# Degree counting with one-hot matmuls in a four-layer graph network: one slot per 64x50 product, or two slots per 128x100 product

**Profiler page.** The page is one execution under the profiler, slowest core; times in us unless marked ns, Lnnn a source line. Parts: engine busy times, 40 slices in busy tenths (PEclk is TensorE's granted clock), DMA queues, the critical chain, the costliest instruction groups (busy, mean ns, idle before and its releaser), DMA issues. The chain is left out here.

```text
span 3708.8 us, 58302 instructions
## 1 busy us (share of the span) xinstructions
PE 2352.1 (63%) x22671; PEld 1990.6 (54%) x22783; DVE 2991.9 (81%) x2634; ACT 831.9 (22%) x678; POOL 2579.1 (70%) x2698
## 2 busy tenths in 40 slices
PE   8578888887477777777645455554554555666652
PEld 8577778776466667665333333333433444444442
DVE  6789999997699999994377777777755988988895
ACT  0011111111132232224422222232331111111111
POOL 2577777776677777773377777777736777777775
PEclk9989998997698988887777777777777888888886
DMA  2112222222233343344412222212232212212221
GB/s 49 33 51 67 59 58 59 66 59 56 61 102 98 91 104 95 91 107 150 185 51 59 51 59 51 59 52 58 59 134 69 59 51 59 59 51 59 59 59 43
DMA packets 134728, 263.11 MB, mean 71 GB/s; under 512 B 62981, under 2 KB 62981, under 8 KB 131381
## 3 DMA queue, kind: packets, MB, share of 16 engines
q1 hardware_dynamic: 46182, 173.10, 13.2%
q0 software_dynamic: 85344, 87.56, 12.4%
q10 hardware_dynamic: 3149, 1.71, 0.2%
HBM read 117.40 MB, written 144.26 MB: 71 GB/s over the span
## 5 line engine op out<-in xcount | busy, mean ns | idle before, releaser
L498 POOL DMA_INDIRECT got<-table,idx x2567 | 2441.4, 951 | 949.2 <-issue 773.9
L617 ACT COPY run<-msgT 128x1472 f32<-128x1472 f32 x136 | 377.4, 2775 | 973.1 <-DVE msgT L1173 973.0
L1074 DVE TENSOR_TENSOR ytiles<-psB,ytiles 128x3200 bf16<-128x3200 f16 x264 | 478.8, 1814 | 6.8 <-PE psB L730 1.7
L730 PE MATMUL psB<-hist_mem,ytiles 128*128 128x192 bf16 x3300 | 349.8, 272 | 208.9 <-DVE ytiles L1074 208.9
L835 PE MATMUL psA<-ytiles,hist_mem 128*128 128x128 bf16 x6600 | 456.3, 239 | 30.9 <-DVE ytiles L1090 30.9
L835 PEld LDWEIGHTS psA<-ytiles,hist_mem 128*128 128x128 bf16 x6600 | 445.7, 109 | 47.4 <-DVE ytiles L1090 31.4
L1173 DVE TENSOR_TENSOR_SCAN msgT<-psB,msgT 128x506 f32<-128x506 f32 (+1 forms) x408 | 451.3, 1161 | 4.8
L730 PEld LDWEIGHTS psB<-hist_mem,ytiles 128*128 128x128 bf16 x3300 | 313.6, 109 | 230.6 <-DVE ytiles L1074 200.4
L1122 DVE TENSOR_REDUCE got<-attr_mem 128x64 f32<-128x1024 f32 (+1 forms) x165 | 430.1, 2607 | 5.7
L807 PE MATMUL psB<-ident_h,src_c 128*128 128x128 f16 x165 | 30.8, 282 | 594.5 <-DVE ytiles L1090 396.6
L730 PE MATMUL psB<-parts,ytiles 128*128 128x192 bf16 x3300 | 349.5, 272 | 88.2 <-DVE ytiles L1074 88.2
(11 more groups left out here) (196 smaller groups left out, 3152.0 us busy)
## 6 DMA issues: line engine op xcount, KB each, us to landing
running_sums<-run SPq DMA_DIRECT2D x136, 736.0 KB
got<-table,idx POOLq DMA_INDIRECT x2567
table<-ytiles SPq DMA_DIRECT2D x25, 1024.0 KB, 3.9
attr_mem<-in_edge_attr_dram SPq DMA_DIRECT2D x68, 368.0 KB
table<-ytiles SPq DMA_DIRECT2D x25, 512.0 KB, 2.7
ends_sum<-running_sums,end_i POOLq DMA_INDIRECT x100, 2.5
table<-side SPq DMA_DIRECT2D x5, 160.0 KB, 2.2
table<-feats SPq DMA_DIRECT2D x5, 160.0 KB, 2.0
```

The costliest lines, as they stand in the source:

```text
L498: nc.gpsimd.indirect_dma_start(out=got[b][:, s * D:(s + 1) * D], out_offset=None, in_=tables[layer], in_offset=bass.IndirectOffsetOnAxis(a ...
L617: nc.scalar.copy(run[b][:, :].rearrange("p (t f) -> p f t", f=D), msgT[b][:, :, :]).then_inc(s_run[b], 1)
L730: last = nc.tensor.matmul(picked(pair_number(layer, b, j))[:, s, :, :].rearrange("p k f -> p (k f)"), hot_src[i % HOTS][:, c, :], table_pa ...
L1074: nc.vector.tensor_tensor(hot_src[i % HOTS], node_rows[:, i, :].unsqueeze(1) .broadcast_to([P, COLS, P]), ramp_src, ALU.is_equal).then_inc ...
```

**Old kernel.**

| | before |
|---|---|
| median of 3 runs | 3706.88 us (3705.62 to 3708.99) |
| span of the profiled execution | 3708.8 us |
| TensorE matmul, busy | 2352.1 us (63%) |
| TensorE weight load, busy | 1990.6 us (54%) |
| VectorE, busy | 2991.9 us (81%) |
| ScalarE, busy | 831.9 us (22%) |
| GpSimd, busy | 2579.1 us (70%) |
| DMA | 263.11 MB, mean 71 GB/s |

**Task.**

```python
in_deg  = segment_sum(ones, dst, num_segments=n)
out_deg = segment_sum(ones, src, num_segments=n)
d_in  = rsqrt(maximum(in_deg, 1.0))[:, None]
d_out = rsqrt(maximum(out_deg, 1.0))[:, None]
h = features * d_out                       # scaled before the gather of layer 0
m = h[src] * w[:, None]
agg = segment_sum(m, dst, num_segments=n)
h = agg * d_in
return h @ W.T + b                         # then layers 1 to 3, each with its own gather and segment sum
```

**Change tried.** The low one-hots are laid out as 12 pairs of slots (24 slots, the last one zero in the high one-hot), so that the two slots of a pair lie side by side for each of the 64 values. One matmul takes a pair: 128 weight columns (64 values by 2 slots) against 100 moving columns (50 values by 2 slots). Of its product only the entries whose two slot indices are equal are counts; a strided selection of the identity matrix adds the two matching halves when the degrees are spread over the partitions.

```diff
@@ -62,7 +62,8 @@
     AHEAD = {2: 1, 3: 2}
     PICKED_CHUNKS = 2 * PAIRS - 1
     PARAMS = 16 * 10
-    INITS = 8
+    INITS = 11
+    CP = C + 1
     INEXACT = dict(allow_small_or_imprecise_dtypes=True)
 
     Y = 3
...
@@ -128,14 +129,14 @@
         msgT = [sb(f"msgT{b}", [P, D, C]) for b in range(2)]
         run = [sb(f"run{b}", [P, C * D]) for b in range(2)]
 
-        HIST = (HALF + HC) * C
+        HIST = (HALF + HC) * CP
         hist_mem = sb("hist_mem", [P, 3 * HIST], bf16)
 
         def hist_low(n):
-            return hist_mem[:, n * HIST:n * HIST + HALF * C].rearrange("p (w t) -> p w t", t=C)
+            return hist_mem[:, n * HIST:n * HIST + HALF * CP].rearrange("p (k w s) -> p k w s", w=HALF, s=2)
 
         def hist_high(n):
-            return hist_mem[:, n * HIST + HALF * C:(n + 1) * HIST].rearrange("p (w t) -> p w t", t=C)
+            return hist_mem[:, n * HIST + HALF * CP:(n + 1) * HIST].rearrange("p (w t) -> p w t", t=CP)
 
         hot_lo, hot_hi = [hist_low(0), hist_low(1)], [hist_high(0), hist_high(1)]
         ramp_lo = hist_low(2)
...
@@ -116,7 +117,7 @@
-        src_lo, src_hi, dst_lo, dst_hi = (sb(n, [P, SLOTS], bf16) for n in ("src_lo", "src_hi", "dst_lo", "dst_hi"))
+        src_lo, src_hi, dst_lo, dst_hi = (sb(n, [P, SLOTS + 1], bf16) for n in ("src_lo", "src_hi", "dst_lo", "dst_hi"))
...
-        zero_b = sb("zero_b", [P, HALF], bf16)
+        zero_b = sb("zero_b", [P, P], bf16)
...
-        deg64 = sb("deg64", [HALF, HC])
+        pair_deg = sb("pair_deg", [P, HC, 2])
...
-        hist = psA[0:HALF, 3 * BANK:3 * BANK + HC]
+        hist = psA[:, 3 * BANK:3 * BANK + 2 * HC]
...
@@ -444,8 +445,9 @@
             made = [
                 nc.gpsimd.iota(ramp_f[:, :], pattern=[[1, P]], base=0, channel_multiplier=0, **INEXACT),
                 nc.gpsimd.iota(part_f[:, :], pattern=[[0, 1]], base=0, channel_multiplier=1, **INEXACT),
-                nc.gpsimd.iota(ramp_lo, pattern=[[1, HALF], [0, C]], base=0, channel_multiplier=0, **INEXACT),
-                nc.gpsimd.iota(ramp_hi, pattern=[[1, 2], [2, HCH], [0, C]], base=0, channel_multiplier=0,
+                nc.gpsimd.iota(ramp_lo, pattern=[[0, CP // 2], [1, HALF], [0, 2]], base=0, channel_multiplier=0,
+                               **INEXACT),
+                nc.gpsimd.iota(ramp_hi, pattern=[[1, 2], [2, HCH], [0, CP]], base=0, channel_multiplier=0,
                                **INEXACT),
                 nc.gpsimd.iota(carry_hot[:, :], pattern=[[1, NPAD]], base=0, channel_multiplier=0, **INEXACT),
                 nc.gpsimd.memset(ones[:, :], 1.0),
@@ -692,8 +694,9 @@
         def _(pe):
             def count(base, trip, b):
                 pe.wait_ge(s_hot[b], 2 * (base + trip) + 2)
-                for s in range(C):
-                    last = nc.tensor.matmul(hist, hot_lo[b][:, :, s], hot_hi[b][:, :, s],
+                for k in range(CP // 2):
+                    last = nc.tensor.matmul(hist, hot_lo[b][:, k, :, :].rearrange("p w s -> p (w s)"),
+                                            hot_hi[b][:, :, 2 * k:2 * k + 2],
                                             start=False, stop=False, skip_group_check=True)
                 last.then_inc(s_cnt[b], 1)
 
@@ -733,7 +736,7 @@
                         last.then_inc(s_mul, 1)
 
             def bound(start):
-                last = nc.tensor.matmul(hist, zero_b[:, :], zero_b[:, 0:HC], start=start, stop=not start,
+                last = nc.tensor.matmul(hist, zero_b[:, :], zero_b[:, 0:2 * HC], start=start, stop=not start,
                                         skip_group_check=True)
                 if not start:
                     last.then_inc(s_cnt64, 1)
@@ -741,8 +744,9 @@
             def spread_degrees(n):
                 pe.wait_ge(s_deg64, n)
                 for h in range(2):
-                    last = nc.tensor.matmul(deg_ps[h * HALF:(h + 1) * HALF, :], ident[0:HALF, 0:HALF],
-                                            deg64[:, h * HCH:(h + 1) * HCH], start=True, stop=True)
+                    for s in range(2):
+                        last = nc.tensor.matmul(deg_ps[h * HALF:(h + 1) * HALF, :], ident[:, s:P:2],
+                                                pair_deg[:, h * HCH:(h + 1) * HCH, s], start=(s == 0), stop=(s == 1))
                 last.then_inc(s_deg, 1)
 
             PARTS = 4
@@ -959,27 +963,30 @@
 
             for t, value in ((src_i[:, SLOTS:], 0), (rows2[:, SLOTS:], 0), (rows3[:, SLOTS:], 0),
                              (feats[:, COLS - 1, :], 0.0), (next_i[:, :], -1), (zero_b[:, :], 0.0),
+                             (hot_hi[0][:, :, C], 0.0), (hot_hi[1][:, :, C], 0.0), (src_lo[:, SLOTS:], 0.0),
                              (msgT[1][:, :, C - 1], 0.0), (zero_row[:, :], 0.0)):
                 nc.vector.memset(t, value).then_inc(s_init, 1)
 
 
             def split(nodes, lo, hi):
                 link(nc.vector.tensor_scalar(key_i[:, :], nodes, HALF - 1, None, ALU.bitwise_and))
-                link(nc.vector.tensor_copy(lo[:, :], key_i[:, :]))
+                link(nc.vector.tensor_copy(lo[:, 0:SLOTS], key_i[:, :]))
 
                 link(nc.vector.memset(lo[HALF:HALF + 1, 0:OVERLAP], -1.0))
                 link(nc.vector.tensor_scalar(key_i[:, :], nodes, HALF.bit_length() - 1, None,
                                              ALU.logical_shift_right))
-                link(nc.vector.tensor_copy(hi[:, :], key_i[:, :]))
+                link(nc.vector.tensor_copy(hi[:, 0:SLOTS], key_i[:, :]))
 
             def hot(base, trip, b, lo, hi):
                 if not (base == 0 and isinstance(trip, int) and trip == 0):
                     v.wait_ge(s_cnt[b], base + trip)
-                at = bass.ds(trip * (2 * C) + b * C, C)
-                for t, ramp, part, w in ((hot_lo, ramp_lo, lo, HALF), (hot_hi, ramp_hi, hi, HC)):
-                    nc.vector.tensor_tensor(t[b], ramp,
-                                            part[:, at].unsqueeze(1).broadcast_to([P, w, C]),
-                                            ALU.is_equal).then_inc(s_hot[b], 1)
+                low = lo[:, bass.ds(trip * (2 * C) + b * C, CP)].rearrange("p (k s) -> p k s", s=2)
+                high = hi[:, bass.ds(trip * (2 * C) + b * C, C)]
+                nc.vector.tensor_tensor(hot_lo[b], ramp_lo, low.unsqueeze(2).broadcast_to([P, CP // 2, HALF, 2]),
+                                        ALU.is_equal).then_inc(s_hot[b], 1)
+                nc.vector.tensor_tensor(hot_hi[b][:, :, 0:C], ramp_hi[:, :, 0:C],
+                                        high.unsqueeze(1).broadcast_to([P, HC, C]),
+                                        ALU.is_equal).then_inc(s_hot[b], 1)
 
             v.wait_ge(s_pool, 2)
             link(nc.vector.tensor_scalar(ident_b[:, :], ramp_f[:, :], part_f[:, 0:1], None, ALU.is_equal))
@@ -997,7 +1004,7 @@
                     hot(0, trip, b, src_lo, src_hi)
             link(nc.vector.tensor_scalar(src_c[:, :], src_i[:, 0:SLOTS], -float(CENTER), None, ALU.add))
             v.wait_ge(s_cnt64, 1)
-            nc.vector.tensor_copy(deg64[:, :], hist).then_inc(s_deg64, 1)
+            nc.vector.tensor_copy(pair_deg[:, :, :], hist.rearrange("p (h s) -> p h s", s=2)).then_inc(s_deg64, 1)
             v.wait_ge(s_deg, 1)
             nc.vector.tensor_scalar(deg_out[:, :], deg_ps, 1.0, None, ALU.max).then_inc(s_clip, 1)
 
...
+            link(nc.vector.memset(dst_lo[:, SLOTS:], 0.0))
...
```

**Estimate beforehand.** The prediction took TensorE to bound the source counting before layer 0. Waits removed there (34 us) plus shorter waits behind the last one-hots (3) less added work (3) gave 34 us: 3673 us, range 3664 to 3694.

**Effect.** About level: a run takes 0.49% more time than it did.

The change made the kernel slower: 3725.43 us (3724.06 to 3726.46) against 3707.35 us, four runs of each (one more of the kernel before than above), a ratio of 1.0049 (95% interval 1.0034 to 1.0063). The forecast was 3673 us, faster, with a range of 3664 to 3694 us.

The account below looks back on a forecast made before the run.

Parts of the forecast that it names:

- The counting phase was TensorE's and became VectorE's: Source counting before layer 0: twelve matmuls take 1.1 to 1.4 us, below VectorE's 1.6 to 1.75 a chunk; about 34 us go.
- the wait behind the last one-hots: End of source counting: the 3.34 us wait shortens by about 1.5 us, and once more behind layer 0.
- the waits that stayed: Source counting: some 7 of 41.5 us stay, as four batches of relation matmuls (3.75 us each) hold TensorE.
- Each low one-hot costs about 0.03 us more, 2 us in all: VectorE's low one-hots: 64 added elements in each cost about 0.03 us, 68 times, 2 us.
- the half rate: Low one-hots in runs of two: 0.75 us more each, 25 us more in layer 0, near 3722 us; slower 0.06.
- In layer 0 shorter counting on TensorE gives almost nothing: Layer 0: VectorE is busy 97.49 of 100 us, so shorter counting on TensorE gains almost nothing.
- a lower clock: A less busy TensorE is granted a lower clock, costing part of the gain only, near 3690 us; no chance of its own.

**Why the prediction was wrong.**

**The main cause.** To count, VectorE makes a low and a high one-hot for every chunk of 23 slots, 34 chunks for the sources in a counting phase ahead of layer 0, and 34 for the targets inside layer 0. With the change every second low one-hot went from 0.93 to about 1.74 us, because its operand now advances in pairs that begin at an odd element. That is 0.8 us for 34 of the 68, some 27 us. With 24 slots stored per chunk, so that all pairs begin even, the one-hots took 0.94 us and the kernel fell from a ratio of 1.0049 to 0.9971 of the kernel before, 0.0078 or about 29 us; in the traces the counting phase became 10.8 us shorter and layer 0 15.9 us. That is more than the whole loss of 18 us: without this cost the change is a gain of about 11 us.

**The counting phase was TensorE's and became VectorE's: right.** VectorE's wait for TensorE in it fell from 41.5 to 8.5 us (7 forecast), and the wait behind the last one-hots by 2.3 us, by 1.7 us once more behind layer 0 (1.5 forecast each). The 12 matmuls of a chunk took 1.24 us where 23 took 2.95. As forecast, the waits that stayed lie behind the four batches of relation matmuls; that their sum came so near owes something to luck, since with 24 slots stored per chunk, and so without the slow one-hots, the four came to 11.8 us. The phase was still to end some 34 us earlier and ended 17.2 us earlier.

**"Each low one-hot costs about 0.03 us more, 2 us in all": the first step that failed.** Measured were 0.8 us more for every second one, some 27 us in all. The forecast took the price per element from a kernel that reads runs of 23 slots. In that kernel runs that begin at an odd element cost nothing (929 to 934 ns for all 34 in layer 0), and the forecast carried this to runs of two. The forecast did name the half rate as the strongest way to the other side, at 3722 us, but gave "slower" 6 in 100, and meant all one-hots where it was every second. That its 3722 lies so close to the 3725 measured is luck: half of the one-hots that it priced stayed fast, and two losses that it did not have, told below, made up for them. The Trainium skill, "Vector Engine (DVE) Microarchitecture Reference", section 5.1 on performance modes, has a two-source operation on 16-bit operands of step one take two elements a tick, and states that 4-byte alignment makes no difference. For the runs of 23 the trace agrees; for runs of two it does not: 1.73 us against 0.93 us for the same 1536 elements, and here the measurement decides.

**"In layer 0 shorter counting on TensorE gives almost nothing": it cost time.** VectorE was the full engine there, as read. But in a chunk of the kernel after, TensorE stood idle for up to 4.2 us before one of its picks (25 matmuls that take slots from the table parts), and that pick then ran at a granted clock of 0.50 (1.2 GHz), 4.18 us instead of 2.24. Before the change the slow stretch had mostly fallen on the pick right behind the counting, for which nothing waited: the later pick was slow in 11 of 30 chunks before, and in all 30 after. VectorE's waits for TensorE rose from 9.3 to 24.6 us. With 24 slots stored per chunk, 34 matmuls of zeros, useless to the result, behind each chunk's counting made the kernel 17.8 us faster, and the waits were 10.5 us; in that run the chunks whose later pick ran at full speed took 21.2 us, as in the kernel before, and the others 21.6 to 23.3 us. With 23 slots stored, and so with odd starts, the same 34 did next to nothing (3724.33 us). So the cost of the shorter counting is shown by removal only without the slow one-hots. Of the 35.3 us that layer 0 lost, 15.9 went with the even starts, 13.0 more with the useless matmuls, and 6.5 stayed. The forecast named a lower clock as a loss of part of the gain (near 3690 us), not as waits of VectorE in layer 0.

**A term that was left out.** GpSimd's iota, which makes the pattern that the low parts are compared with (the low ramp), went from 2.68 to 8.65 us when its pattern got runs of two, and VectorE's first operation, which ran beside it, from 2.65 to 8.14. The first one-hot came 5.1 us later. With 24 slots stored per chunk and the ramp made from one pair and copied, the kernel was 8.3 us faster than with the 24 slots alone, and the counting phase ended at 94.8 us, 35.7 us earlier than before the change, about what the forecast had wanted. Some 3.9 of the 8.3 us are the earlier start; the rest goes with one wait fewer for TensorE in the phase, which can be missing without this edit too.

**What stays open.** With 24 slots stored and the useless matmuls, layer 0's stretch was still 771.4 us against 764.9 before. Of these 6.5 us, 5.3 lie in the 30 chunks, in which the later pick was still slow in 21 against 11 before. Why the useless matmuls win nothing with odd starts is open. All three edits together were not run; if their gains add, the kernel would be some 37 us faster than the one before, an estimate from 3684.83 us less the 8.3.

**What to carry to other kernels.**

When a layout is changed for one engine, price the operation of the engine that makes the layout with its new runs and, as chunks come in turn, with the start of every chunk; an odd chunk length makes every second one a case of its own, which a mean hides and least/median/greatest shows. Where two engines alternate inside a loop and one of them is full, ask where the other's saved time goes in the cycle: if it becomes idle time ahead of work that is waited for, the granted clock behind that stretch is part of the price. Look there at single chunks and not at the mean clock: with odd starts the useless matmuls raised the mean from 0.87 to 0.91, and no time was won. Setup patterns belong to the change as well: the pattern with runs of two took GpSimd 8.65 us instead of 2.68.

**What the runs showed of the hardware.**

- A 16-bit comparison of 1536 elements with an operand in repeated pairs took 0.93 us with even and 1.73 us with odd starts; with runs of 23 the start made no difference (0.929 to 0.934 us).
- An iota of 1536 elements in runs of two took 8.65 us, one of 1472 elements in runs of 23 took 2.68 us, and a VectorE operation started beside either one ended with it.
- Work that was useless to the result sped up the kernel: with 24 slots stored per chunk, 1.68 us of matmuls of zeros per chunk raised the mean granted clock in layer 0 from 0.89 to 0.94 and saved 17.8 us.
- In the two runs with 34 matmuls of zeros per chunk, after idle stretches of one length, 3.3 us, the same 25 matmuls took 2.24 us in 11 of 60 chunks and 3.1 to 4.2 us in the others. The chunks with the fast ones took 21.2 us, none with the slow ones less than 21.6 us.
